# Attention scores, one head at a time in four 32-row strips of the array, in place of block-diagonal keys of four heads

**Profile.** One profiled execution on the slowest core, in us unless ns is written; L12 is line 12 of the kernel. 1 busy time (PEld: TensorE's weight loads), 2 busy tenths in 40 slices (PEclk: granted clock), 3 DMA queues, 4 the chain that ended last, 5 costly groups with the idle time before them and its releaser, 6 DMA issues.

```text
span 693.2 us, 13833 instructions
## 1 busy us (share of the span) xinstructions
PE 542.9 (78%) x3698; PEld 402.0 (58%) x3698; DVE 466.1 (67%) x1215; ACT 327.6 (47%) x818; POOL 290.8 (42%) x309
## 2 busy tenths in 40 slices
PE   3168898989999999999999943059899998999200
PEld 2034565656666666666666521049899898899200
DVE  5057566767787787787765356976666665666498
ACT  1101566656566566666557675035455454455000
POOL 6533323436564455654223444914444443444200
PEclk9555799999999999999999975569999999999755
DMA  5144344445444454544421072623433333333495
GB/s 137 52 128 137 99 125 116 111 119 148 126 132 126 134 140 121 146 112 123 124 79 36 32 169 66 145 62 97 122 106 108 110 109 108 100 101 88 155 274 177
DMA packets 59073, 81.45 MB, mean 117 GB/s; under 512 B 7886, under 2 KB 50773, under 8 KB 58926
## 3 DMA queue, kind: packets, MB, share of 16 engines
q1 hardware_dynamic: 48646, 60.67, 31.1%
q0 software_dynamic: 6912, 16.86, 8.7%
q10 hardware_dynamic: 3456, 3.16, 1.6%
HBM read 46.36 MB, written 36.26 MB: 119 GB/s over the span
## 4 chain that ended last, share of the span: by engine, by line
DMA 38%; SPq 21%; PE 20%; DVE 12%; issue 6%; POOL 2%; ACT 1%; DVEq 0%; POOLq 0%; ACTq 0%
DMA stage<-hl 22%; SPq L321 8%; SPq L333 7%; PE t_ps L862 6%; PE m_ps L884 4%; DVE yo L1224 4%; DMA xt<-xs 4%; DMA ys<-ysb,xt 4%; DMA mstage<-nmt 4%; DMA xs<-rows,slotu 3%; DVE tcol L1164 2%; PE s_ps L850 2%; PE o_ps L697 2%; PE t_ps L685 2%; PE o_ps L872 1%
## 5 line engine op out<-in xcount | busy, mean ns | idle before, releaser
L935 DVE TENSOR_REDUCE nm<-s_ps 128x2 f32<-128x512 f32 x256 | 171.1, 681 | 76.3 <-PE s_ps L674 74.7
L514 ACT ACTIVATE pt<-t_ps 128x512 f32<-128x512 f32 x256 | 139.3, 599 | 67.1 <-PE t_ps L685 66.0
L482 POOL DMA_INDIRECT ys<-ysb,xt x80 | 78.1, 977 | 117.8 <-DVE ysb L1201 110.1
L674 PE MATMUL s_ps<-kbd,qs 96*128 96x512 f32 x256 | 110.9, 509 | 19.6 <-DMA kbd<-stage 15.7
L685 PE MATMUL t_ps<-qs,kbd 104*128 104x256 f32 x512 | 90.6, 297 | 10.5 <-DMA qs<-mstage 5.9
L685 PEld LDWEIGHTS t_ps<-qs,kbd 104*128 104x128 f32 x512 | 78.7, 193 | 27.5 <-ACT pt L514 9.2
L697 PE MATMUL o_ps<-pt,vt 128*32 128x256 f32 x1024 | 82.7, 395 | 0.0
L862 PE MATMUL t_ps<-w_hi,xtt 128*128 x320 | 79.2, 329 | 1.7 <-DVE xtt L1181 1.7
L448 POOL DMA_INDIRECT xs<-rows,slotu x64 | 64.2, 1003 | 25.1 <-issue 17.5
L674 PEld LDWEIGHTS s_ps<-kbd,qs 96*128 96x128 f32 x256 | 47.9, 206 | 46.3 <-DVE nm L935 17.9
L884 PE MATMUL m_ps<-w_hi,hst 88*128 x320 | 71.3, 304 | 0.2 <-DVE hst L1194 0.2
(11 more groups left out here) (130 smaller groups left out, 987.5 us busy)
## 6 DMA issues: line engine op xcount, KB each, us to landing
stage<-hl SPq DMA_DIRECT2D x96, 128.0 KB
xt<-xs SPq DMA_DIRECT2D x80, 129.0 KB, 2.1
yg<-ys SPq DMA_DIRECT2D x16, 512.0 KB, 4.9
qs<-stage SPq DMA_DIRECT2D x16, 384.0 KB
kbd<-stage SPq DMA_DIRECT2D x64, 96.0 KB
w_lo<-w SPq DMA_DIRECT2D x16, 352.0 KB, 8.7
w_lo<-w SPq DMA_DIRECT2D x1, 2816.0 KB
x_all<-x SPq DMA_DIRECT2D x16, 128.0 KB, 2.1
```

The costliest lines, as they stand in the source:

```text
L482: pool.indirect_dma_start(ys, bass.IndirectOffsetOnAxis(ap=xt[:, i % TS, N + 1:N + 2].bitcast(U32), axis=0), ysb[:, i % TS, :], None, boun ...
L514: act.activation(pt[:, pair % 2, 2 * hh:2 * hh + 2, :].rearrange("p j n -> p (j n)"), t_ps[hh][:, :], ACT.Exp, scale=SCALE).then_inc(exp_d ...
L674: mm = pe.matmul(s_ps[hh][:, :], qs[0:QK, b % QSLOTS, g, c * P:(c + 1) * P], kbd[0:QK, b % QSLOTS, g, 2 * hh:2 * hh + 2, :].rearrange("p j ...
L935: dve.tensor_reduce(nm[:, b % 2, at:at + HG * NC + 1:HG * NC], s_ps[hh][:, :].rearrange("p (j n) -> p j n", j=2), AX.X, ALU.max, negate=Tr ...
```

**Timings so far.**

- median of 3 runs: 697.08 us (693.7 to 701.84)
- profiled execution, span: 693.2 us
- TensorE matmul / weight load busy: 542.9 us (78%) / 402.0 us (58%)
- VectorE busy: 466.1 us (67%)
- ScalarE busy: 327.6 us (47%)
- GpSimd busy: 290.8 us (42%)
- scores matmuls (line 674): x256, 110.9 us
- transposed scores matmuls (line 685): x512, 90.6 us
- row maxima on VectorE (line 935): x256, 171.1 us
- packets of SyncE's queue: 48646, 60.67 MB

**Computes.**

```python
# x, ctx: (16, 128, 256) f32; 16 heads of HD = 8
q = rotary(Wq @ layernorm(x) + bq);  k = rotary(Wk @ ctx + bk)
v = Wv @ ctx + bv
scores = einsum('bdhn,bdhm->bhnm', q, k) / sqrt(8)
x = x + Wm @ einsum('bhnm,bdhm->bdhn', softmax(scores), v) + bm
# then: layernorm, top 4 of 16 experts for each of 2048 rows, a shared expert, the sum
x = x + ffn(layernorm(x))
```

**Modification.** Each head of a group now has a strip of 32 partitions of its own, of which 24 (26 with the maxima) are used: `qk` holds queries and keys side by side, and there are no zeros and no block diagonal. A pair p is no longer one half of the columns for four heads, but two heads with both halves. The two heads' matmuls alternate between two strips, and `scores_t` of a pair uses the two strips that `scores` doesn't. A matmul of `scores` now has 24 rows and 256 columns instead of 96 rows and 512 columns, and there are four in place of two for each pair; `scores_t` keeps four of 256 columns. PE waits once per pair, for both banks, where it waited for each bank before its matmuls. The reload is four transfers of whole rows, the maxima's two in place of one. `values` runs once per group over both halves. The initial zeros and the DMAs of ones go.

```diff
-QK = HJ * TERMS * HD
-QKM = QK + 2 * HJ
+STRIP = P // HJ
+QK = TERMS * HD
+QKM = QK + 2
...
-        kbd = sb("kbd", [P, QSLOTS, HG, HJ, N], F32R)
-        qs = sb("qs", [P, QSLOTS, HG, N], F32R)
+        qk = sb("qk", [P, QSLOTS, 2, HG, N], F32R)
...
-                by_row = stage[s].rearrange("i j t (d g) n -> i (j t d) g n", g=HG)
-                sp.dma_start(qs[0:QK, q].rearrange("r g n -> r (g n)").bitcast(F32),
-                             by_row[0].rearrange("r g n -> r (g n)")).then_inc(q_loaded[q], 16)
+                by_row = stage[s].rearrange("i j t (d g) n -> j (t d) i (g n)", g=HG)
                 for j in range(HJ):
-                    rows_j = slice(j * TERMS * HD, (j + 1) * TERMS * HD)
-                    sp.dma_start(kbd[rows_j, q, :, j, :].bitcast(F32), by_row[1, rows_j]).then_inc(q_loaded[q], 16)
+                    sp.dma_start(qk[strip(j, QK), q].rearrange("r i g n -> r i (g n)").bitcast(F32), by_row[j]).then_inc(q_loaded[q], 16)
...
-                sp.dma_start(qs[QK:QKM, q].rearrange("r g n -> r (g n)").bitcast(F32),
-                             mstage[s].rearrange("j t a n -> (j t) (a n)")).then_inc(m_loaded[q], 16)
+                for i in range(2):
+                    sp.dma_start(qk[QK + i::STRIP, q, 0].rearrange("r g n -> r (g n)").bitcast(F32),
+                                 mstage[s, :, i].rearrange("j a n -> j (a n)")).then_inc(m_loaded[q], 16)
...
             def scores(b, p):
-                g, c = p // NC, p % NC
-                for hh in range(2):
-                    u = 16 * b + 2 * p + hh
-                    if u >= 2:
-                        pe.wait_ge(max_taken, u - 1)
-                    mm = pe.matmul(s_ps[hh][:, :], qs[0:QK, b % QSLOTS, g, c * P:(c + 1) * P],
-                                   kbd[0:QK, b % QSLOTS, g, 2 * hh:2 * hh + 2, :].rearrange("p j n -> p (j n)"), start=True, stop=True)
-                    mm.then_inc(s_ready, 1)
+                g, q = p // 2, b % QSLOTS
+                heads = [2 * (p % 2) + hh for hh in range(2)]
+                if 16 * b + 2 * p >= 2:
+                    pe.wait_ge(max_taken, 16 * b + 2 * p)
+                for c in range(NC):
+                    for hh, j in enumerate(heads):
+                        mm = pe.matmul(s_ps[hh][:, c * N:(c + 1) * N], qk[strip(j, QK), q, 0, g, c * P:(c + 1) * P],
+                                       qk[strip(j, QK), q, 1, g, :], start=True, stop=True)
+                        if c == NC - 1:
+                            mm.then_inc(s_ready, 1)
 
             def scores_t(b, p):
-                g, c = p // NC, p % NC
-                for hh in range(2):
-                    v = 16 * b + 2 * p + hh
-                    if v >= 2:
-                        pe.wait_ge(exp_done, v - 1)
-                    for j in (2 * hh, 2 * hh + 1):
-                        mm = pe.matmul(t_ps[hh][:, (j % 2) * N:(j % 2 + 1) * N], kbd[0:QKM, b % QSLOTS, g, j, c * P:(c + 1) * P],
-                                       qs[0:QKM, b % QSLOTS, g, :], start=True, stop=True)
-                    mm.then_inc(t_ready, 1)
+                g, q = p // 2, b % QSLOTS
+                heads = [2 * (1 - p % 2) + hh for hh in range(2)]
+                if 16 * b + 2 * p >= 2:
+                    pe.wait_ge(exp_done, 16 * b + 2 * p)
+                for c in range(NC):
+                    for hh, j in enumerate(heads):
+                        mm = pe.matmul(t_ps[hh][:, c * N:(c + 1) * N], qk[strip(j, QKM), q, 1, g, c * P:(c + 1) * P],
+                                       qk[strip(j, QKM), q, 0, g, :], start=True, stop=True)
+                        if c == NC - 1:
+                            mm.then_inc(t_ready, 1)
...
                     if live(t - 2):
                         scores_t(t - 2, p)
-                        if p > 0:
-                            values(t - 2, p - 1)
+                        if p >= 2:
+                            values(t - 2, p // 2 - 1, p % 2)
```

More of the change, by code:

```diff
@@ L29 @@
 TERMS = 3
-QK = HJ * TERMS * HD
-QKM = QK + 2 * HJ
+STRIP = P // HJ
+QK = TERMS * HD
+QKM = QK + 2
+SPARE = 10240
 PAIRS = HG * NC
@@ L115, in build @@
         keys_at = here()
-        kbd = sb("kbd", [P, QSLOTS, HG, HJ, N], F32R)
-        qs = sb("qs", [P, QSLOTS, HG, N], F32R)
-        values_at = here()
-        pt = sb("pt", [P, 2, HJ, N])
+        spare = sb("spare", [P, SPARE])
+        qk = sb("qk", [P, QSLOTS, 2, HG, N], F32R)
+        pt = sb("pt", [P, 2, HJ, NC, N])
         vt = sb("vt", [P, 2, NC, H, 32])
@@ L159, in over @@
             return found
[L160 to L164, removed]
+        w13_hi, w2_lo, xtt, w2_hi, tril, padrow = over(
+            keys_at, route_at, ("w13_hi", [P, 2, E, 2 * HID], F32R), ("w2_lo", [HH, 2, E, N], F32R),
+            ("xtt", [P, 2, 2, 2 * P], F32R), ("w2_hi", [HH, 2, E, N], F32R), ("tril", [P, E, E], F32), ("padrow", [P, ROW], F32))
         big, tab, h1, hu, hs, hst, ysb, xt = over(
@@ L169, in build @@
             ("ysb", [P, TS, N], F32), ("xt", [P, TS, ROW], F32))
-        yg, yo = over(keys_at, values_at, ("yg", [P, YSLOTS, TOPK, N], F32), ("yo", [P, OSLOTS, N], F32))
+        yg, yo = over(keys_at, route_at, ("yg", [P, YSLOTS, TOPK, N], F32), ("yo", [P, OSLOTS, N], F32))
         ident = cst_sb[:, C_ID:C_ID + P]
@@ L198, in build @@
         fill_done = sem("fill_done")
-        zero_done = sem("zero_done")
         sign_done = sem("sign_done")
-        keyones = sem("keyones")
         ln1_step = sem("ln1_step")
@@ L278, in live, with strip @@
             return 0 <= b < B
+        def strip(j, n):
+            return slice(STRIP * j, STRIP * j + n)
         def bank(o, g):
@@ L315, in stage_split @@
                 if b >= 2:
-                    sp.wait_ge(q_loaded[(b - 2) % QSLOTS], 80 * ((b - 2) // QSLOTS + 1))
+                    sp.wait_ge(q_loaded[(b - 2) % QSLOTS], 64 * ((b - 2) // QSLOTS + 1))
                 sp.wait_ge(high_ready, b + 1)
@@ L337, in load_max @@
                 if b >= 2:
-                    sp.wait_ge(m_loaded[(b - 2) % QSLOTS], 16 * ((b - 2) // QSLOTS + 1))
+                    sp.wait_ge(m_loaded[(b - 2) % QSLOTS], 32 * ((b - 2) // QSLOTS + 1))
                 sp.wait_ge(nmh_ready, b + 1)
@@ L351, in _ @@
             load(2)
[L353 to L360, removed]
+            sp.wait_ge(fill_done, 2)
             for t in STEPS:
@@ L373, in _ @@
             sp.wait_ge(t_ready, 16 * B)
-            sp.wait_ge(pv_done, PAIRS * B)
+            sp.wait_ge(pv_done, HG * B)
             sp.dma_start(w2_lo[:].rearrange("p c e n -> p (c e n)").bitcast(F32), w2.rearrange("p c e n -> p (c e n)")).then_inc(w2_loaded, 16)
@@ L410, in _ @@
         def _(pool):
-            for q in (0, 1):
-                pool.memset(kbd[:, q].rearrange("p g j n -> p (g j n)").bitcast(F32), 0.0).then_inc(fill_done, 1)
+            pool.memset(qk[:, :, 1].rearrange("p q g n -> p q (g n)").bitcast(F32), 1.0).then_inc(fill_done, 1)
             pool.memset(vt[:], 1.0).then_inc(fill_done, 1)
@@ L510, in exps @@
                     act.wait_ge(t_ready, v + 1)
[L511 to L514, removed]
+                    g, j = p // 2, 2 * (1 - p % 2) + hh
+                    if HG * b + g >= 2:
+                        act.wait_ge(pv_done, HG * b + g - 1)
+                    act.activation(pt[:, g % 2, j].rearrange("p c n -> p (c n)"), t_ps[hh][:, :],
                                    ACT.Exp, scale=SCALE).then_inc(exp_done, 1)
             def take_xo(b, half):
-                act.wait_ge(pv_done, PAIRS * b + 4 * (half + 1))
+                act.wait_ge(pv_done, HG * b + 2 * (half + 1))
                 if b >= 1:
@@ L696, in values @@
+            def values(b, g, c):
+                if c == 0:
+                    pe.wait_ge(exp_done, 16 * b + 4 * g + 4)
+                    if g % 2 == 0 and b >= 1:
+                        pe.wait_ge(xo_taken, 2 * (b - 1) + g // 2 + 1)
+                    if g == 0:
+                        pe.wait_ge(vt_taken, b + 1)
                 for j in range(HJ):
                     mm = pe.matmul(bank(o_ps, g)[32 * j:32 * j + 32, :], vt[:, b % 2, c, g * HJ + j, :],
-                                   pt[:, (PAIRS * b + p) % 2, j, :], start=(c == 0), stop=(c == NC - 1))
@@ L699, in values @@
-                mm.then_inc(pv_done, 1)
+                                   pt[:, g % 2, j, c, :], start=(c == 0), stop=(c == NC - 1))
+                if c == NC - 1:
+                    mm.then_inc(pv_done, 1)
             def turn_max(b):
@@ L792, in _ @@
             for t in STEPS:
-                if t == 2:
-                    pe.wait_ge(keyones, 16 * HJ * QSLOTS // 2)
                 for p in range(PAIRS):
                     if p == 0 and live(t):
-                        pe.wait_ge(q_loaded[t % QSLOTS], 80 * (t // QSLOTS + 1))
+                        pe.wait_ge(q_loaded[t % QSLOTS], 64 * (t // QSLOTS + 1))
                     if live(t):
@@ L802, in _ @@
                     if p == 0 and live(t - 2):
```

(24 more changed lines are left out.)

**Effect.** Run time went up by 7.0%.

The changed kernel took 744.07 us against 696.11 us before: 1.070 times the time, 95% interval 1.066 to 1.074. It is slower by 48 us, where 672 us had been forecast.

What follows compares the result with a forecast made beforehand. SyncE's queue was taken to bound the attention, TensorE and VectorE close behind. Shorter reloads would allow 37 us, but the serial loop limits the step to 21.2 to 19.6 us, 16 steps saving 25 us: 672 us, range 650 to 697.

Steps and rivals of the forecast that it cites:

- SyncE's queue bounds the attention: Attention: SyncE's queue, not TensorE, sets the end; waits run through issues and transfers only, one step about 21.2 us.
- The 21.2 us: Attention: step length read between the queries' reload issues at 276.22 and 297.44 us.
- The chain gets 1.8 us shorter per step: SyncE in the attention: cheaper reload issue less 0.34 us for a second maxima transfer, net 1.8 us less per step.
- the 1.5 forecast: Reload on SyncE: four transfers of whole rows at about 0.38 us each, 1.5 us of issue.
- The further 0.5 us that the six stores' issue was to lose: Stores on SyncE: of 5.51 us issue, say 0.5 us more may go with fewer packets ahead of them.
- Two strips run side by side, some 0.5 us each: TensorE: a pair's scores (0.82 us) and transposed scores (0.64 us) fall to some 0.5 us each; TensorE keeps up.
- A serial loop of 2.4 us a pair, 19.2 a step: Attention: single wait chains scores 0.5, two maxima of 0.69, VectorE work 0.4, latency 0.1; step about 19.6 us.
- The strongest way to the other side: Attention: strips don't overlap or tiling switches drain the array; step 22.4 us, 716 us; slower by over 1%: 0.12.

Runs made afterwards that it cites:

- the fill: Changed kernel plus six groups of four useless matmuls per attention step, only where TensorE idles; 723.97 us, ratio 1.038.

**Why the prediction was wrong.**

**The main cause.** The strips made TensorE idle between pairs, the chip then granted it half its clock, and the matmuls that nobody had touched got slower. This was shown for at least 20 of the 48 us; some 18 to 21 us stay open and are told below. In the changed kernel TensorE waits 0.8 to 1 us for the row maxima before the scores of two pairs of each step; from 256 to 260 us it is busy for 2.2 of 4 us, and from 260 to 266 us the granted clock is 0.50 (1.2 GHz), where the kernel before kept 0.99 on average from 130 to 340 us. In that stretch the scores, the transposed scores, the value matmuls, the shared expert's product and the key projection took 0.80, 0.79, 1.08, 2.08 and 1.91 us; at full clock, read from the run with useless matmuls in the idle places, they take 0.50, 0.50, 0.64, 1.13 and 1.03 us. The difference is 2.9 us, and the step grew by 2.7 to 2.9 us, from 21.0 or 21.2 us to 23.9. The growth stands where these matmuls stand: the first seven pairs take 16.5 us where they took 16.9 us, and from the eighth pair's scores to the next step's first it is 7.3 to 7.4 us in nine steps out of nine, where it was 4.4 to 4.9 us. Two things show that this is cause and not company. Useless matmuls put into the idle places alone, with nothing taken away, made the changed kernel faster, from 744.1 to 724.0 us, and with the maxima's transfer moved ahead in its queue as well to 714.7 us (from 747.6 us with that move alone); no other way in which added work on TensorE makes a kernel faster is seen in these traces. And within one execution of the last of these runs, with the same program in each step, the stretch behind the eighth pair took 4.7 us in the five steps at full clock and 6.3 to 7.6 us in the four with a half clock.

The Trainium skill, page "TensorE: Matmul & The Clock Gate", section "Part 1: The HAM clock gate (the "warmup" mystery)", says that a monitor sets the clock "based on how busy the PE has been recently". By that rule the trace agrees: the clock fell within the stretch from 256 to 260 us, in which TensorE was busy for 2.2 of 4 us, and came back at about 266 us, after unbroken work from 260 us on.

**"SyncE's queue bounds the attention": right for the kernel before, lost in the changed one.** In the kernel before the chain of waits from 130 to 340 us is issues and transfers alone, one step 21.0 to 21.2 us. In the changed one SyncE's chain has no part in the steady steps; SyncE itself waits for the other engines. The 21.2 us were also carried over to all 16 steps, whose mean was 20.3 us. The swap of two transfers on it, without the fill, left the time where it was (747.6 against 744.1 us).

**"The chain gets 1.8 us shorter per step": wrong even where SyncE binds.** The reload's issue did fall, from 3.6 to 1.56 us, near the 1.5 forecast. But the next transfer in the same queue, the maxima's store, waits behind the data of the reload: 4.1 to 5.9 us from its issue to the maxima's reload in most steps of the changed kernel, with or without useless matmuls in TensorE's idle places, against 2.6 before. The second maxima transfer brought that reload from 0.30 to 1.05 us. In the step from 85 us on, in which SyncE waited for no other engine in either kernel, its round took 20.35 us after and 18.9 us before; and with TensorE's idle time filled it bound at 22.9 us in the step from 264.6 to 287.6 us. The term of 1.8 us saved was in truth about 1.4 us added: 2.0 us less of issue, some 2.6 more of waiting, 0.75 for the second maxima transfer. The further 0.5 us that the six stores' issue was to lose did not come where SyncE binds: 6.1 us in that step of 22.9 us, 5.5 before. This second limit costs 5 to 9 us once the clock is back (724.0 against 714.7 us, with intervals that overlap), and nothing before that.

**"Two strips run side by side, some 0.5 us each": right, and understated.** All four strips run at once: eight matmuls of both kinds in 0.55 us, where a pair took 0.82 and 0.64 us before. The Trainium skill, page "TensorE: Matmul & The Clock Gate", section "Part 3: Packing small matmuls — row/col tiling", says that the array can be addressed in 32x32 tiles and run several matmuls at the same time. By that rule the trace agrees, by the 0.55 us just given.

**"A serial loop of 2.4 us a pair, 19.2 a step": the loop is there, and this is the step that failed.** The single wait was to make a loop of a pair's scores, their two maxima and the VectorE work between. Seven of the eight pairs take about what it gave, 16.5 us together or 2.36 us each. The eighth was priced like them, and with every matmul at full clock. Behind its scores stand the shared expert's product, the key projection and the last value matmuls: 4.7 us at full clock in place of 2.4, which alone makes the step 21.2 us, no less than before, and 7.4 us at the half clock of the changed kernel, which makes it 23.9 us. The single wait costs nothing in the kernel with the long matmuls (697.0 against 697.0 us). In the changed kernel, putting the waits back bank by bank gave 12 us (732.1 against 744.1 us), with the clock still at 0.85 in the steps but higher in the first half of the tail (1.00 against 0.65). What the sum left out is the rest of TensorE's step, and what its clock does when 0.5 us of work stands where 1.4 stood. Full clock was read from the rows before and carried over to a kernel whose TensorE was no longer full.

**"The strongest way to the other side": right in sign, wrong in mechanism.** It had the strips failing to overlap and the array draining, 716 us. The strips overlapped, and it was just this that opened the idle time. Of its other half, a drain of the array at each switch between kinds of tiling, the traces show little: the idle time before weight loads for which the profile names no releaser is 42 us from 130 to 340 us after and 37 us before, some 0.6 us a step.

**What stays open.** With useless matmuls in the idle places and the maxima moved ahead of the reload the kernel is, at 714.7 us, still some 18 to 21 us above the one before. The traces place this: 20.8 us per step against 20.3 from first to last scores (332.5 against 325.4 us), and a tail of 42.1 against 33.9 us. Part may be the added work itself, 7% of the chain between 240 and 300 us, and part is a half clock that still comes in four of nine steps and costs 1.6 to 2.9 us each time. The value matmuls by whole groups, which leave the first two pairs of a step with none and put two calls at its end, may be another part. In the tail TensorE waits 4.9 us for the exponentials before transposed scores, where it waited 1.1 us before; but neither the order of the value matmuls nor the tail was tried alone, so its 8 us are not split up. Why useless work in the form of strip matmuls in the same places helped less (737.7 us in place of 724.0, with intervals that meet) is open too.

**What to carry to other kernels.**

Before you make matmuls shorter in a stage where TensorE is full but not alone on the chain, ask what will fill the time: if it is a wait for an engine that drains its banks, look at the granted clock stretch by stretch, since a saving there can be paid back by matmuls far from the edit. A time taken at full clock holds only as long as TensorE stays as busy as in the trace it was read from; a quick test is to put useless matmuls into the idle places and see whether the kernel gets faster. A loop that fits seven of eight rounds is not yet the step: price the round that holds the rest of the work by itself. And a transfer that is issued faster is not done faster: what stands next in its queue waits for the data, so a small transfer on the chain is worth trying ahead of the large one.

**What the runs showed of the hardware that was not expected.**

Doing more made it faster: 1024 value instructions more took the changed kernel from 744.1 to 733.0 us, and 768 more in the idle places to 724.0 us.

Not any work does. With each strip matmul doubled the kernel took 773.7 us, and the clock still fell to half once a step.

The clock fell with no long pause. In the changed kernel no single wait of TensorE between 240 and 300 us is longer than 1.01 us, and yet the granted clock was 0.50 for some 7 us of each step of 23.9 us.

A small store behind a large reload in one queue took 4.65 us to land, and 1.9 us where the reload had been issued more slowly ahead of it, in four cut-up transfers over 3.2 us.
